# A graph layer over 50,000 nodes on one core: the order of loads and stores on SyncE, of moments and rounding on ScalarE, and of aggregation and edge part on VectorE

### What does this kernel compute?

```python
def reference(x, src, dst, w):
    h = jnp.maximum(layernorm(x), 0.0)              # no scale, no shift
    msgs = h[src]
    summed = segment_sum(msgs, dst, num_segments=50000)
    deg = segment_sum(ones, dst, num_segments=50000)
    mean = summed / jnp.maximum(deg, 1.0)[:, None]
    message = jnp.concatenate([h, mean], axis=-1)   # 50000 x 1024
    weighted = jnp.einsum('of,nf->no', w, message)  # w is 512 x 1024
    return x + jnp.maximum(weighted, 0.0)
```

### Which lines change?

In SyncE's `node_group` the load of turned x moves from in front of the store to behind it, and takes the group four ahead of the loop's counter instead of three; the first call loads group 3 by itself. The wait that guards its buffer goes up by one group with it. On ScalarE the moments of the group two ahead are computed in front of the rounding of the group one ahead, in the same step, instead of one step later. On VectorE, in the last step of each group, the reciprocal of the root and the aggregation come in front of the edge part instead of behind it, and the second statistics of a group come in front of `n_low`. No operation is added or dropped.

```diff
--- before.py
+++ after.py
@@ -354,15 +354,13 @@
             def node_group(it, s):
 
                 b, ks = later((it, s), XR, XR - 1)
-                if not (is_first(it) and s == 0):
+                if is_first(it) and s == 0:
+                    sp.wait_ge(n_centered, 1)
+                    load_turned(0, 3)
+                else:
                     pit, pk = later((it, s), XR, -1)
                     sp.wait_ge(n_stored[pk], 16 * (pit + 1))
                 load_group(b, ks)
-                if g_inside(it, s + 3):
-
-                    sp.wait_ge(n_centered, it * XR + s + 1)
-                    load_turned(it, s + 3)
-
                 t0 = it * NB + s * U
                 if isinstance(it, int) and t0 >= TN:
                     sp.wait_ge(n_added, TN + 1)
@@ -370,6 +368,10 @@
                     return
                 sp.wait_ge(n_added, t0 + U)
                 sp.dma_start(out_grid[:, bass.ds(t0, U), :], xn[:, s, :, :]).then_inc(n_stored[s], 16)
+                if g_inside(it, s + 4):
+
+                    sp.wait_ge(n_centered, it * XR + s + 2)
+                    load_turned(it, s + 4)
 
             groups = TN // U + 1
             loop(sp, groups, XR, node_group, XR)
@@ -726,9 +728,8 @@
                 if not (is_first(it) and k == 0):
                     n_relu_step(it, k - 1)
                 if k % U == 0:
+                    n_moments(it, k // U + 2)
                     n_high(it, k // U + 1)
-                if k % U == 1:
-                    n_moments(it, k // U + 2)
                 if k % U == U - 1:
                     n_sqrt(it, k // U + 2)
 
@@ -1120,6 +1121,11 @@
 
             def node_step(it, k):
 
+                if k % U == U - 1:
+                    stats = it * (XR * 2) + (k // U + 3) * 2
+                    dve.wait_ge(n_stats, min(stats, 2 * NG - 1) if isinstance(it, int) else stats)
+                    n_root_step(it, k // U + 1)
+                    n_aggr_step(it, k // U + 2)
                 if not (is_first(it) and k == 0):
                     n_edge_part(it, k - 1)
                 if k % U == 0:
@@ -1130,14 +1136,10 @@
                     n_root_step(0, 0)
                     n_chain_step(0, 0)
                     n_scale_step(0, 0)
+                n_stats_step(it, k + 2 * U)
                 if k % U == 1:
                     n_low(it, k // U + 1)
-                n_stats_step(it, k + 2 * U)
                 if k % U == U - 1:
-                    stats = it * (XR * 2) + (k // U + 3) * 2
-                    dve.wait_ge(n_stats, min(stats, 2 * NG - 1) if isinstance(it, int) else stats)
-                    n_root_step(it, k // U + 1)
-                    n_aggr_step(it, k // U + 2)
                     n_chain_step(it, k // U + 1)
                     n_scale_step(it, k // U + 1)
```

### What does the profiler show before the change?

One profiled execution on the slowest core, in us unless ns is written; L12 is line 12 of the kernel. 1 busy time (PEld: TensorE's weight loads), 2 busy tenths in 40 slices (PEclk: granted clock), 3 DMA queues, 4 the chain that ended last, 5 costly groups with the idle time before them and its releaser, 6 DMA issues.

```text
span 1607.4 us, 29436 instructions
## 1 busy us (share of the span) xinstructions
PE 1488.4 (93%) x6660; PEld 1171.4 (73%) x6660; DVE 1350.6 (84%) x3199; ACT 923.6 (57%) x1786; POOL 1157.4 (72%) x1221
## 2 busy tenths in 40 slices
PE   3999999988999999999999999999999999999997
PEld 2788888877877777777777777777777777777775
DVE  5999999977888887888888888888888888878885
ACT  2666666655655655555555565555555556555563
POOL 6777777707877777777777777777777777777776
PEclk9999999999999999999999999999999999999999
DMA  5676776765777888878888788888888878888884
GB/s 141 179 188 181 182 192 187 202 227 212 288 254 253 269 268 264 268 256 261 271 260 274 258 258 272 263 266 266 262 268 262 279 257 267 266 260 272 259 258 159
DMA packets 116510, 390.95 MB, mean 243 GB/s; under 512 B 34848, under 2 KB 35268, under 8 KB 116232
## 3 DMA queue, kind: packets, MB, share of 16 engines
q1 hardware_dynamic: 74056, 341.59, 63.9%
q0 software_dynamic: 42432, 49.12, 12.9%
HBM read 341.71 MB, written 128.39 MB: 292 GB/s over the span
## 4 chain that ended last, share of the span: by engine, by line
POOL 32%; issue 32%; PE 19%; DMA 11%; DVE 2%; POOLq 2%; ACT 1%; SPq 1%; DVEq 0%; ACTq 0%
POOL xe L541 19%; POOL d_all L552 11%; DMA out<-d_all 8%; PE ps_a L1174 5%; PE ps_a L1175 5%; PE ps_a L1177 5%; PE ps_h L1210 2%; POOL node_idx L521 1%; DMA edge_rows<-a_out 1%; DVE agg L1006 1%; POOLq L541 1%; DVE ps_c L924 1%; POOLq L550 1%; DMA slot_of_node<-edge_idx 0%; DMA x_turned<-xt 0%
## 5 line engine op out<-in xcount | busy, mean ns | idle before, releaser
L552 POOL TENSOR_TENSOR d_all<-d_all,a_out 128x512 f32<-128x512 f32 x391 | 504.8, 1291 | 245.4 <-ACT a_out L721 232.5
L541 POOL DMA_INDIRECT xe<-edge_rows,node_idx x391 | 397.0, 1015 | 67.8 <-issue 39.0
L721 ACT ACTIVATE a_out<-a_out,n_small 128x512 f32<-128x512 f32 x391 | 281.3, 719 | 275.7 <-DVE a_out L1115 275.7
L1174 PE MATMUL ps_h<-w_hi,h_hi 128*128 128x512 f32 x1044 | 424.5, 407 | 0.0
L1175 PE MATMUL ps_h<-w_lo,h_hi 128*128 128x512 f32 x1044 | 413.1, 396 | 0.0
L631 ACT ACTIVATE h_hi<-ps_c 128x1536 fp32r<-128x1536 f32 x131 | 189.6, 1447 | 239.4 <-DVE ps_c L924 239.4
L924 DVE TENSOR_TENSOR ps_c<-x_turned,ps_m 128x1536 f32<-128x1536 f32 x131 | 229.6, 1752 | 104.6 <-DMA x_turned<-xt 102.2
L1177 PE MATMUL ps_h<-w_hi,h_lo 128*128 128x512 f32 x1044 | 286.4, 396 | 0.0
L935 DVE SCALAR_TENSOR_TENSOR h_lo<-ps_c,h_hi 128x1536 fp32r<-128x1536 f32 x131 | 229.0, 1748 | 37.4 <-ACT h_hi L631 37.1
L1177 PEld LDWEIGHTS ps_h<-w_hi,h_lo 128*128 128x128 f32 x1044 | 196.2, 188 | 48.3
L1175 PEld LDWEIGHTS ps_h<-w_lo,h_hi 128*128 128x128 f32 x1044 | 197.0, 189 | 42.2
(11 more groups left out here) (102 smaller groups left out, 1972.5 us busy)
## 6 DMA issues: line engine op xcount, KB each, us to landing
d_all<-x SPq DMA_DIRECT2D x130, 768.0 KB, 4.6
x_turned<-xt SPq DMA_DIRECT2D x130, 768.0 KB, 6.9
out<-d_all SPq DMA_DIRECT2D x130, 768.0 KB, 8.2
edge_rows<-a_out SPq DMA_DIRECT2D x98, 256.0 KB, 3.6
xe<-edge_rows,node_idx POOLq DMA_INDIRECT x391, 6.2
d_all<-sorted_dst SPq DMA_DIRECT2D x16, 384.0 KB, 5.3
w_rows<-wt SPq DMA_DIRECT2D x2, 1024.0 KB, 10.9
xe<-x,edge_idx POOLq DMA_INDIRECT x98, 5.1
```

What stands on the lines that cost most here:

```text
L541: pool.indirect_dma_start(gathered[0:rows, r, :], None, a_dram, bass.IndirectOffsetOnAxis(node_idx[0:rows, (k // U) % 3, k % U:k % U + 1], 0),
L552: nc.gpsimd.tensor_tensor(place, place, y[0:rows, n_place(k), :], ALU.add).then_inc(n_added, 1)
L721: nc.scalar.activation(y[0:rows, n_place(k), :], y[0:rows, n_place(k), :], ACT.Relu, scale=n_small[0:rows, (k // U) % 3, 4, k % U:k % U + ...
L1174: nc.tensor.matmul(ps[0:rows, :], hi[:, c, 0:rows], w_hi[:, w0 + c, :], start=(c == 0), stop=False)
```

### What were the times without the change?

| | us |
|---|---|
| median of 3 runs | 1607.96 (1607.03 to 1612.6) |
| the profiled execution: its time, its span | 1609.18, 1607.4 |
| PE busy in the span | 1488.4 (93%) |
| DVE (VectorE) busy | 1350.6 (84%) |
| POOL (GpSimd) busy | 1157.4 (72%) |
| ACT (ScalarE) busy | 923.6 (57%) |
| mean granted clock of TensorE | 0.997 |

### What happened to the run time?

The kernel now needs 5.3% less time.

The changed kernel takes 1523.37 us (median of 4 runs, 1521.57 to 1525.36) against 1608.01 us before: ratio 0.9469, interval 0.9447 to 0.949. Against the forecast of 1532 us that is 9 us faster.

The account below looks back on a forecast made before the run. SyncE's store chain was taken to bound the node stage at about 9.5 us a group, TensorE afterwards at 8.9; 0.6 us times 131 groups is 79 us off 1608.01, less a little for in-order waits, giving 1532 us, range 1510 to 1570.

Parts of the forecast that it names:

- SyncE's chain: Node stage: a store's 8.2 us landing plus two issues of about 0.6 us each sets the beat, 9.4 us a group.
- The store's landing: SyncE, node stage: with one load ahead instead of two, 6 to 7 us to landing plus 0.6, no longer binding.
- The moments fill ScalarE's 2 us wait ahead of the rounding: ScalarE, node stage: the moments, moved ahead of the rounding, fit into the 2 us it waits there.
- The aggregation ahead of the edge part: VectorE, node stage: the aggregation comes 0.7 us earlier, ahead of an eviction; TensorE's transposes waited 80.4 us for it.
- TensorE's gap of 0.6 us: TensorE's idle time per group, transposes waiting for aggregation and moments; closing it over 131 groups gains 79 us.
- TensorE then sets the beat: Node stage after the change: TensorE's own work bounds each group at 8.9 us, or 8.8 without hiccups.
- VectorE was called safe at 7.85 us busy a group: Node stage: VectorE's 7.85 us a group stays below TensorE's beat, though in-order waits may keep some gain back.
- waits in order: Node stage: with VectorE near TensorE's beat, in-order waits may leave some gain behind; only a little was taken off.
- The forecast's other side: Node stage: turned x's load competes with the store, which keeps 8.2 us or more; near 1615 us, slower given 0.03.
- The later rounding: ScalarE, node stage, within the other side: rounding comes later and brings TensorE's gap back, ending near 1615 us.
- The share of the transfers: Transfers' busy share in the node stage goes from 81% to about 87%.

### Why was the prediction right, and where it was not?

The kernel went from 1608.01 to 1523.37 us; forecast were 1532 us and a range of 1510 to 1570.

**The cause of the gain, as predicted, is SyncE's chain.** Before, one group took a store's landing of 8.2 us and about 1.2 us of issues up to the next store, and SyncE waited 905.7 us for landings. With only the load of turned x moved behind the store and taken four groups ahead (SyncE's part alone), and nothing changed on the other engines, the kernel took 1510.34 us. With only the other two parts of the change it took 1607.54 us against 1608.06 us of the kernel before, and with the whole change but the load back in front of the store 1599.66 us. So moving one issue is what gains, 98 us; the other two parts together cost 13 us.

**The store's landing was mis-sized.** The forecast was 6 to 7 us behind one load; it was 3.7 us. SyncE now waits for GpSimd's additions between load and store (537.8 us in all), so the load has nearly always landed when the store is issued. Before, the store was issued 1.1 us behind the load of x, which lands in 4.6 us, and 0.6 us behind the load of turned x, which lands in 6.9 us. The error didn't matter: by estimate 7 us and two issues of 0.6 us are 8.2 us, below the beat of 8.85 us that was measured. For a transfer that GpSimd issues, the Trainium skill ("DMA: Bandwidth & Descriptors", "Anatomy of one DMA — SWDGE (gpsimd) path", the two cost components) gives a fit of 2.0 us and the bytes at 436 GB/s; for these 786,432 bytes that makes an estimate of 3.8 us. This store is issued by SyncE, for which that section has no fit; the trace comes near the estimate all the same for the store of the changed kernel (3.7 us), and not for the same store behind two loads (8.2 us).

**"The moments fill ScalarE's 2 us wait ahead of the rounding" was the step that failed.** About half of that wait was there because the centring was late, and it was late because of SyncE. With SyncE's part alone it is 1.0 us (78.0 us in 80 groups, with the moments behind the rounding), and about 2 us of moments don't fit in: in the changed kernel the rounding starts 0.9 us behind the end of the centring (1004.86 and 1003.93), with SyncE's part alone at once (1001.72 and 1001.69), and VectorE, in front of its low part, waits for it. A wait that another wait causes is not room. With SyncE's and ScalarE's parts but VectorE's old order the kernel took 1599.18 us, with 1.15 us of waiting a group: nearly the whole gain given back by a chain of 9.35 us over eviction, relu, moments, rounding and low part. With SyncE's and VectorE's parts but the moments behind the rounding it took 1509.19 us. So the 14 us between this and the whole change are the moments'. I had taken ScalarE's idle time off as free and never followed what came behind it.

**The aggregation ahead of the edge part was not what mattered on VectorE.** The forecast counted it as part of closing TensorE's gap of 0.6 us. With SyncE's part alone TensorE has no gap (busy 700.00 of 700 us) without it: the transposes' waits were an effect of the late group, not a cause. What VectorE's part does for the changed kernel is to put 0.69 us of statistics into the wait for the rounding. With that swap alone undone the kernel took 1622.83 us, slower than before the change. That is 24 us more than with the reciprocal and the aggregation put back behind the edge part as well (1599.18 us): with the moments early and the low part first, the early aggregation costs 0.2 us a group. Why it does is not shown, nor whether it still does in the whole change.

**"TensorE then sets the beat" was nearly right.** In the mean between 700 and 1400 us VectorE's centrings start 9.57 us apart before the change and 8.85 us in the changed kernel, where TensorE is busy 99% of the time; with SyncE's part alone they are 8.73 us apart and TensorE is busy throughout. The last two differ by 0.12 us, which times 131 groups makes 16 us by estimate, near the 13 us measured. The forecast had 8.8 to 8.9 us for TensorE's own work, by its busy time while it had gaps; without gaps it was 8.73 us. The chain that ended last in the changed kernel runs over ScalarE's moments and rounding and VectorE, not over TensorE. VectorE was called safe at 7.85 us busy a group; its busy time is still 7.8 us (615.8 us in 700), but waits of 0.5 us and the small gaps between dependent operations bring it to the beat. Its busy time is no bound, since it goes through its program in order: it stood still for 0.5 us while evictions and statistics stood behind the low part. The Trainium skill says of ScalarE, VectorE and GpSimd that their queues are strictly first in, first out ("PSUM — Partial Sum Buffer", "Engine vs sequencer instructions"); this trace agrees, as VectorE started nothing else in that wait.

**That the sum came within 9 us is in part luck.** It took off 79 us for TensorE's gap and gave 3 us back for waits in order. With SyncE's part alone 98 us came off, and the other two parts gave 13 us back: two errors of opposite sign.

**The forecast's other side** (the store keeps 8.2 us because turned x competes with it) didn't come: turned x is issued 0.6 us behind the store, and the store lands in 3.7 us. The later rounding that it named did come, though without a slow store: it is where the 14 us of the moments come from.

**The share of the transfers** was forecast to rise to 87%; it stayed at 80 to 81% with 288 instead of 266 GB/s between 700 and 1400 us. The forecast took the share to grow with the rate, but with SyncE's and ScalarE's parts alone it was 75% at 267 GB/s: at the same rate it fell when the store no longer stood behind two loads.

### What carries over to other kernels?

When a queue waits for a transfer's landing before it issues the next ones, landing plus issues is a beat of its own; put in front of the wait whatever doesn't need it, and look at how much is queued ahead of the transfer waited for. More lead doesn't help while the chain's rate stays. Before work is moved into an engine's idle time, ask what causes that idle time and whether the same change removes it, and take parts of a change one at a time: here one part alone beat all three.

### What was not expected of the hardware?

- A store of 768 KB landed in 8.2 us when it was issued 0.6 us behind one load of the same size and 1.2 us behind another, and in 3.7 us when it was issued 4.8 us (median) behind the load ahead of it, which lands in 4.5 us, and one of the same size followed it by 0.6 us. The gathers of `edge_rows` whose landing the profile has took 2.8 us (median) in the changed kernel, 6.2 us before.
- The transfers' busy share didn't follow the rate: 0.81 at 266 GB/s before, 0.80 at 288 GB/s after, 0.75 at 267 GB/s with SyncE's and ScalarE's parts alone. Here the busy share was no measure of the room left.
- Executions of the kernels with SyncE's chain spread over 1578.57 to 1615.53 us, those without it over less than 4 us for each kernel (1509.4 to 1511.23 with SyncE's part alone). No run tells why.
